# Values of two attentions as two products of 64 token slots on the halves of TensorE's columns

**Trace summary.** How to read it: one execution, slowest core, us unless ns; L and a number is a source line. 1 busy time by engine, 2 the same in 40 slices (tenths; PEclk the granted TensorE clock), 3 DMA queues, 4 the chain that set the end, 5 groups by cost and what they waited for, 6 DMA issues and landing times. The chain is left out here.

```text
span 610.5 us, 11977 instructions
## 1 busy us (share of the span) xinstructions
PE 591.4 (97%) x4263; PEld 424.1 (69%) x4263; DVE 448.5 (73%) x853; ACT 275.9 (45%) x461; POOL 212.4 (35%) x176
## 2 busy tenths in 40 slices
PE   8998999999999999999999999999999999989996
PEld 4456677766677766668888887666666666558884
DVE  4886988788877677477655556678768778889985
ACT  2256344445544445464444324333333333567772
POOL 3220445554445544427644421000000000037994
PEclk9999999999999999999999999999999999999998
DMA  8931577555666554000320002253435334000001
GB/s 265 350 122 28 208 280 283 205 209 214 231 265 238 229 209 163 18 0 1 100 83 0 0 1 81 81 175 115 132 101 160 109 135 118 18 1 1 1 2 60
DMA packets 26268, 76.18 MB, mean 125 GB/s; under 512 B 7056, under 2 KB 7184, under 8 KB 26240
## 3 DMA queue, kind: packets, MB, share of 16 engines
q1 hardware_dynamic: 26240, 75.82, 36.3%
HBM read 74.79 MB, written 1.02 MB: 124 GB/s over the span
## 5 line engine op out<-in xcount | busy, mean ns | idle before, releaser
L1332 PE MATMUL acc<-zT,woring 128*128 128x448 f32 x240 | 98.2, 552 | 0.0
L488 POOL TENSOR_TENSOR rstd<-mv,half 112x1 f32<-112x1 f32 x32 | 17.6, 551 | 227.0 <-DVE mv L862 215.7
L1367 PE MATMUL bank<-xT,wring 128*128 128x384 f32 (+1 forms) x304 | 90.9, 441 | 0.6 <-ACT xT L642 0.6
L508 POOL TENSOR_TENSOR regB<-regB 128x1536 bf16<-128x1536 bf16 (+1 forms) x18 | 49.9, 2770 | 115.9 <-DVE regB L978 115.9
L1367 PEld LDWEIGHTS bank<-xT,wring 128*128 128x128 f32 x304 | 53.0, 190 | 34.6 <-issue 7.8
L1332 PEld LDWEIGHTS acc<-zT,woring 128*128 128x128 f32 x240 | 43.1, 189 | 34.6 <-issue 33.5
L1379 PE MATMUL bank<-wring,xT 128*128 128x128 f32 x512 | 60.5, 276 | 0.0
L1379 PEld LDWEIGHTS bank<-wring,xT 128*128 128x128 f32 x512 | 58.7, 192 | 0.0
L509 POOL TENSOR_TENSOR regA<-regB 128x1536 bf16 (+2 forms) x18 | 50.9, 2827 | 3.6 <-POOL regB L508 2.9
L929 DVE TENSOR_TENSOR smM<-bank,near 128x112 f32<-128x112 f32 x32 | 8.8, 274 | 54.7 <-PE bank L1448 33.3
L1373 PE MATMUL bank<-x_step,wring 128*128 128x384 f32 x128 | 43.9, 486 | 0.0
(11 more groups left out here) (194 smaller groups left out, 1223.8 us busy)
## 6 DMA issues: line engine op xcount, KB each, us to landing
wring<-wqkv SPq DMA_DIRECT2D x16, 768.0 KB, 4.9
regB<-wf SPq DMA_DIRECT2D x16, 768.0 KB, 6.4
wg<-wg SPq DMA_DIRECT2D x16, 768.0 KB, 8.0
regB<-words SPq DMA_DIRECT2D x128, 66.0 KB, 2.3
woring<-wo SPq DMA_DIRECT2D x32, 256.0 KB, 2.7
wring<-wq SPq DMA_DIRECT2D x16, 384.0 KB, 3.2
krT<-scales SPq DMA_DIRECT2D x16, 192.0 KB, 3.2
regB<-scales SPq DMA_DIRECT2D x16, 192.0 KB, 3.2
```

What stands on the lines that cost most here:

```text
L488: nc.gpsimd.tensor_tensor(rstd[:, t:t + 1], mv[:, t, 1:2], half[:, 0:1], ALU.pow).then_inc(rstd_ready, 1)
L508: link(nc.gpsimd.tensor_tensor(qr[:, cc], absw[s][:, cc], qd[:, cc], ALU.add))
L1332: last = mm(acc[o][:, 0:NT], woring[s][:, o * P:(o + 1) * P], zT[:], start=False, stop=at(j, HEADS - 2))
L1367: last = mm(packed(bq, tiles), w[:, k * P:(k + 1) * P], later((spread, dense)[n](xT[:, k, :], tiles)), start=(k == 0), stop=(k == KD - 1))
```

**Starting point.**

- time, median of 3 runs: 612.55 us (612.53 to 615.32)
- profiled execution: time, span: 612.19 us, 610.5 us
- TensorE matmul (PE) busy: 591.4 us, 97%
- TensorE weight load (PEld) busy: 424.1 us, 69%
- VectorE (DVE), ScalarE (ACT), GpSimd (POOL) busy: 448.5, 275.9, 212.4 us
- granted TensorE clock, mean: 0.997
- first attention: values run from: 43.6 to 253.2 us of the span
- second attention: values run from: 371.7 to 525.7 us of the span

**Task.**

```python
def _L0_attn_ref(x, W_K, W_Q, W_V, W_O):
    k = jnp.einsum('ihd,bpd->biph', W_K, x)
    q = jnp.einsum('ihd,bpd->biph', W_Q, x)
    v = jnp.einsum('ihd,bpd->biph', W_V, x)            # 16 heads of 128, d = 512
    ...
    z = jnp.einsum('biqp,biph->biqh', attn, v)
    ...

def _L1_attn_ref(hidden_states, q_proj_w, kv_a_proj_w, kv_a_ln_w, kv_b_proj_w, o_proj_w):
    ...
    kv = _rmsnorm(k_pass_lat, kv_a_ln_w) @ kv_b_proj_w.T   # latent of 128
    kv = kv.reshape(b, s, H, NOPE + V_DIM).transpose(0, 2, 1, 3)
    k_pass = kv[..., :NOPE]
    v = kv[..., NOPE:]
    ...
    out = jnp.einsum('bhqk,bhkd->bhqd', probs, v)
```

**Patch.** Each product that makes values, with 128 token slots as the stationary operand, becomes two products with 64 slots each. They use the same moving operand and write the two halves of the same bank's partitions, so that each stands on one half of the array's columns.

```diff
+            def by_slot_halves(t, x, w, start, stop):
+
+                for h in range(2):
+                    half_ = slice(h * P // 2, (h + 1) * P // 2)
+                    last = mm(bv[half_, t * DH:(t + 1) * DH], x[:, half_], w, start=start, stop=stop)
+                return last
+
             def values(w, t):
                 for k in range(KD):
-                    last = mm(bv[:, t * DH:(t + 1) * DH], xT[:, k, slots(t)], w[:, 1024 + k * P:1024 + (k + 1) * P],
-                              start=(k == 0), stop=(k == KD - 1))
+                    last = by_slot_halves(t, xT[:, k, slots(t)], w[:, 1024 + k * P:1024 + (k + 1) * P],
+                                          k == 0, k == KD - 1)
                 return last
...
                     for t in range(TILES):
                         if n == 1:
-                            last = mm(bv[:, t * DH:(t + 1) * DH], latT[:, slots(t)], w[:, 640:768],
-                                      start=True, stop=True)
+                            last = by_slot_halves(t, latT[:, slots(t)], w[:, 640:768], True, True)
                         elif not first(j):
                             last = values(w, t)
```

**Outcome.** The edit cost 0.55% of the run time.

The kernel became slower: 616.65 us median (614.63 to 619.9, 19 runs) against 613.77 us (611.9 to 616.14, 19 runs) of the kernel before in the same rounds. The ratio is 1.0055, 95% interval 1.0042 to 1.0069, which is 3.4 us (2.6 to 4.2) on 613.77; the two medians lie 2.9 us apart.

What follows compares the result with a forecast made beforehand. TensorE was taken to bound both attentions; 1.3 us gained by pairs against 1.6 to 3.2 us for division changes summed to +0.3 to +1.9 us. Forecast 613.5 us, range 609.5 to 645.

Steps and rivals of the forecast that it cites:

- TensorE bounds both attentions: Both attention loops: TensorE is busy for 97% of the span, so what values cost there is paid almost one for one.
- The chain of waits: Both attentions: the chain of waits was said to end on TensorE, supporting it as the bound; no size of its own.
- a pair of half products takes 111 ns: Values in both attentions: two half passes side by side, loads hidden, save 2 ns on each of 640 passes, 1.3 us.
- 0.87 ns a column: Eight passes moving 384 columns take 2.68 us from start to start; at this price 128 columns cost 111 ns.
- halves run side by side: Split values: called credible because the scores, on quarters of the columns, take 12 ns a pass instead of 24.
- loads might no longer hide on half columns: Split values, strongest opposing case: each load waits for its half's movement, 53 ns more per pair, +34 us, 647 us; no separate chance.
- one more change of the array's division per head: Each of 32 heads: an added change estimated at 0.05 to 0.1 us, 1.6 to 3.2 us in all.
- the sum of +0.3 to +1.9 us: Whole kernel: 1.3 us gained by pairs set against 1.6 to 3.2 us for added changes of the array's division.

**Why the prediction held, and where a term was too small.**

The main cause: TensorE pays for every change between products on its full width and products on a part of it, and the change adds such changes on an engine that hardly ever waits in these loops. A head of the kernel before goes from whole products to the scores on quarters and back; now it goes by way of the halves. Each run of split values, that is, each stretch of them between other products, costs 0.14 us more than a run of whole ones (0.09 going in, 0.05 coming out to the scores). Against that, a pair gains only 2.5 ns; a pair is two half passes in place of one whole pass, and a product is two passes in the trace. That is +0.06 us for a head of the first attention and +0.12 for one of the second; with 0.5 us in the first attention's first head the trace shows 3.2 us, where 3.4 were measured (ratio 1.0055, 613.77 to 616.65 us by the medians).

*That TensorE bounds both attentions, so that costs there are paid one for one: right.* The heads' growth in the trace, 0.8 + 1.9 + 0.5 us, is the growth of the time. TensorE is busy for 196.05 of the 197 us from 57 to 254 us of the span. The chain of waits, which the prediction also named, says nothing of it: it goes back over 3% of the span only, all of it behind the second attention.

*That a pair of half products takes 111 ns, 2 ns less than a whole pass: right, but partly by luck.* It takes 109, against 112 before. Over 640 pairs that is 1.6 us gained, where 1.3 were forecast. The 111 came from 0.87 ns a column, read from eight passes of 384 columns that took 2.68 us right behind the scores. Behind whole products the same eight passes take 2.58 us:

```profile
124.77 2.74 PE L1367 MATMUL bank<-xT,wring 128*128 128x384 f32 x8
127.35 2.74 PE L1373 MATMUL bank<-x_step,wring 128*128 128x384 f32 x8
```

That is 0.84 ns a column, so some 107 ns for 128 (an estimate from these two lines). The other 0.10 us lies in the first pass alone, which took 0.42 us where the next took 0.33: in the row that the prediction used as a price per column stood the price of a change of width.

*That halves run side by side: right, and tested.* With all products of one half first and all of the other after them, in the first attention alone, the values of a head took 6.75 us instead of 3.65 and the kernel 659.07 us (one run) instead of 613.23. Four quarters also run side by side: with values on quarters a group of four takes 109 ns. The Trainium skill, "TensorE: Matmul & The Clock Gate", Part 3 on packing small matmuls, says that products on different column groups run concurrently, and this trace agrees. What that cannot do is shorten a pass that already uses all columns: each half still has to move all 128 columns of the moving operand, and with one half alone at work a pass starts every 109 ns, just as a pair does.

*That loads might no longer hide on half columns (+34 us): did not happen.* A pair would then take 166 ns; it takes 109.

*That one more change of the array's division per head costs 0.05 to 0.1 us, 32 times, 1.6 to 3.2 us: the step that was too small.* A run of split values costs 0.14 us. Thirty-one of them are 4.3 us, less 1.5 for the pairs in them. And the first head was counted as one change, while its values stand alone in four tiles among whole products, with a return each time, 0.25 us more per tile; half of that shows, the rest falls where TensorE waits for the next input tile anyway. So the sum of +0.3 to +1.9 us should have been +3.2. The measured time lies above all of that sum and just on the slow side of half a per cent; that the stated range of 609.5 to 645 us holds it is owed to the room left for loads that no longer hide, which did not come. The direction and the mechanism were right; the size of the change of width was not, 0.05 to 0.1 us where 0.14 were paid.

That it is the change of width, and not the split products, was shown by changing one without the other. With whole and split products by turns in the first attention alone, there were fewer split products and eight entries a head instead of one: 654.94 us, ratio 1.0678, about 0.35 us for each round trip between the widths. With values on quarters of the columns, the width of the scores that follow, and the first head whole, there were 1,824 added passes instead of 640 and no added change of width: 613.53 us, ratio 1.0006 (0.9993 to 1.002). The Trainium skill, "TensorEngine Tiling (Array Packing)", section Tiling Modes, says that a change of tiling mode, not merely of tile, drains the engine. The trace agrees: the first load on half columns starts 0.11 us after the last whole load has ended and together with its own matmul, where before the first load ran 0.10 us ahead.

**What to carry to other kernels.**

Splitting a product that already fills the array into parts that lie side by side gains almost nothing (2.5 ns of 112 a pass here), since each part moves all the columns again. Count the changes between widths before a split: each run on another width costs 0.1 to 0.35 us on a TensorE that is the limit, and neighbours should share a width. A fixed price per run and a price per pass are told apart by two runs of different length in the same trace. Before a price per column is read from a row, look at what stands ahead of it: behind narrower products its first pass holds the price of the change (0.10 us here).

**What the runs showed of the hardware.**

A round trip between full and half width costs 0.25 us and more: it was 0.25 us for each tile of the first head, and 0.35 us where two pairs and two whole passes (0.44 us together) alternate. The first whole pass behind products on quarters takes 0.10 us more than the next, in the kernel before too. One half of the columns takes a pass of 128 columns every 109 ns when nothing runs beside it, and two halves or four quarters by turns take a group every 109, so side by side costs nothing that shows. The kernel with values on quarters, whose trace has 15,625 instructions instead of 11,977, stood still once for 1.15 us in mid-group with nothing to wait for; that a late fetch of instructions did it was not tested.
